# A routed expert network in one chain, with its results added by accumulating DMAs and its layer norm moved beside attention

## Chip, cores and metric

One Trainium2 chip, one core of it, one launch. The metric is device time in microseconds (us). PE is TensorE, DVE VectorE, ACT ScalarE, Pool GpSimd and SP SyncE.

## What is computed

4096 tokens (16 sequences of 256) of width 256 pass through two layers, each a mixing part and a network part, with a residual and a layer norm after each part:

```
x = layernorm(x + timemix(x))              # layer 0: recurrent mixing
x = layernorm(x + routed(x) + sg*shared(x))# layer 0: experts and a shared network
x = layernorm(x + attention(x))            # layer 1
x = layernorm(x + fwht_ffn(x))             # layer 1: hidden -> Hadamard transform -> W2
```

The routed network (E = 16 experts, K = 4 per token, inner width 176):

```
probs = softmax(h @ router_w.T);  top_vals, top_idx = top_k(probs, 4)
top_vals = top_vals / max(sum(top_vals), 1e-9)
y_e = (silu(h @ w_gate_e) * (h @ w_up_e)) @ w_down_e
routed = sum over the token's 4 experts of top_val * y_e
```

In the last network `fwht(hidden) @ W2.T` is computed as `hidden @ fold`, where `fold` is the Hadamard transform of W2: a part across the 128 partitions (a product with a 128x128 sign matrix) and a part across 8 blocks.

## The kernel before

Tokens lie in `x` as 32 tiles of 128 tokens (partitions) by 256 columns. Matrix products are made of three f16 products of high and low halves (`split_matmul`, lines 111 to 113). The stages run one after the other, each in a block of its own that ends when all five engines are through:

1. `load_stage`, `time_mix_stage`: 8 groups of 4 tiles. SP loads the experts' weights in eighths of a group, which Pool splits; after the fifth eighth SP issues ten fills with zeros of the slot tensors, 256 KB each (line 276).
2. `router_stage`: `groups` copies x (Pool half, ACT half), transposes it on PE and forms the logits; Pool waits for one load (`loaded`) before its first copy. Then DVE runs a chain of some 45 `link`s, each waiting for the last: softmax, the four largest of 16, and for each chosen pair of token and expert a slot in a table sorted by expert. PE counts the mask for it (lines 697 and 698). Each expert begins a fresh tile of 128 slots.
3. `feed_forward_stage(..., shared=True)`: the shared network, 8 iterations of 4 tiles. Beside it Pool scatters each token's row (f16 high and low halves, 1 KB) to its four slots with indirect DMAs (line 945). The tokens are in two chains (even and odd tiles), with tensors of their own; each scatter waits for the one before it on its chain.
4. `expert_stage` three times. `even_` runs the 80 slot tiles of chain 0: SP loads a tile of rows 5 ahead (line 1192), PE turns it (line 1221), multiplies with gate and up (expert number read from `k.expert`), turns the hidden, multiplies down; ACT and DVE evict; DVE copies the result to `y` (line 1359), SP stores it to `results` (line 1204). SP issues a tile's load only after the store ahead of it in its program. DVE also works out the weights (`factor_step`) and Pool splits layer 1's weights (line 1485). The body of the loop is 20 tiles. `odd_` does the same for chain 1 and meanwhile gathers (Pool, line 1293) and mixes (DVE, line 1385) the even tokens' four results, with layer norm. `last_` gathers and mixes the odd tokens, 16 tiles, while PE folds W2 (line 1523: 8 x 8 blocks) and SP loads the attention constants and `bias`.
5. `attention_stage`: first constants (Pool), then a prologue (phase A of sequence 0: copy of x, transposes, q, k, v and the row maxima), then 4 groups (`AU`) of 4 sequences. In each sequence 12 units go from PE (scores) to ACT (exponential) to Pool (times `bias`) to PE (values). The layer norm of a group is at its last sequence (`NORM_AT`, `SQRT_AT`, `OUT_AT`). Pool copies x two sequences ahead (`phase_a(n + 2)`).
6. `layer1_network_stage`, 8 groups of 4 tiles, with the folded W2.

## Time and profile before

| | us |
|---|---|
| median of 3 runs (1891.77 to 1894.35) | 1893.31 |
| the profiled execution | 1897.74 |
| its span, first to last instruction | 1895.9 |
| PE busy | 1486.0 (78%) |
| DVE busy | 1124.9 (59%) |
| ACT busy | 805.1 (42%) |
| Pool busy | 727.8 (38%) |

Stage bounds in the span, from the first and last instruction of each: time mixing to 301.8, routing to 369.4, shared network to 601.5, even chain to 813.7, odd chain to 1040.3, `last_` to 1147.8, attention to about 1618, the last network to 1895.9.

How to read the rows: a timeline row gives start and duration in us, the engine, the line, output and inputs by name, how many like instructions were merged (x4), and in brackets how long the engine was idle before it and what released it. "issue" is time in which it waited for nothing that the profile shows. A row of a queue (SPq) is the issue of a DMA; when it lands is in the DMA view. `l_hi` and `l_lo` stand for the weight buffers of both layers. Idle time of an engine that doesn't set the pace costs nothing.

### The profile page before, as it was taken

The page shows a single profiled execution, that of the slowest core. Times are in us where ns is not written, and L with a number is a line of the kernel's source. Part 1 is how long each engine was busy: PE and PEld are TensorE (multiplying, and loading weights), DVE is VectorE, ACT ScalarE, POOL GpSimd, SP SyncE. Part 2 cuts the span into 40 slices and gives each one's busy share as a digit, 9 for nine tenths or more (in the row PEclk, how much of TensorE's full clock was granted, in tenths as well). Part 3 has the DMA queues.
Part 4 walks back from the last instruction along what each step waited for, and adds up shares of the span by engine and source line. Part 5 has one row for each costly group of instructions (what it writes and reads, how often), then busy time and mean ns, then how long its engine had stood idle before and what let it go on. Part 6 is the DMA issues. An engine that isn't in the chain of part 4 may idle for free. (4 is left out here: it accounts for less than half of the span.)

```text
span 1895.9 us, 37968 instructions
## 1 busy us (share of the span) xinstructions
PE 1486.0 (78%) x10883; PEld 977.8 (52%) x10885; DVE 1124.9 (59%) x2397; ACT 805.1 (42%) x1611; POOL 727.8 (38%) x740
## 2 busy tenths in 40 slices
PE   3575754299996899978887604998989897899998
PEld 1232324177775666646665502555556554456565
DVE  3889893765553444446655445676666666355554
ACT  3656553144443444434555002444444444244343
POOL 2454641055553011133221672776766676000000
PEclk9788875599998999989999857999989999899999
DMA  6234340022222344444444430000000000000000
GB/s 219 93 108 155 108 158 2 3 73 77 77 77 78 114 122 123 122 126 137 136 133 127 155 89 6 2 2 1 1 2 1 2 1 1 1 12 23 11 22 23
DMA packets 92754, 129.07 MB, mean 68 GB/s; under 512 B 12416, under 2 KB 72704, under 8 KB 92288
## 3 DMA queue, kind: packets, MB, share of 16 engines
q1 hardware_dynamic: 80384, 94.37, 15.6%
q0 software_dynamic: 12288, 33.57, 5.7%
q8 instruction: 56, 0.92, 0.2%
q14 instruction: 26, 0.21, 0.0%
HBM read 63.67 MB, written 64.23 MB: 67 GB/s over the span
## 5 line engine op out<-in xcount | busy, mean ns | idle before, releaser
L1707 POOL TENSOR_TENSOR moe_lo<-moe_lo,moe_hi 128x512 f32<-128x512 f32 x192 | 245.4, 1295 | 150.9 <-ACT moe_lo L1884 148.9
L1884 ACT ACTIVATE moe_lo<-ps 128x512 f32<-128x512 f32 x192 | 114.4, 596 | 157.2 <-PE ps L1818 154.9
L1931 DVE TENSOR_REDUCE at_top<-ps 128x2 f32<-128x512 f32 (+1 forms) x204 | 130.6, 681 | 68.5 <-PE ps L1772 66.3
L945 POOL DMA_INDIRECT slots<-sh_split,sh_slot x128 | 124.4, 972 | 103.6 <-DMA slots<-sh_split,sh_slot 58.7
L111 PE MATMUL ps<-tm_xhi,l_hi 128*128 128x512 f16 x192 | 79.4, 413 | 65.3 <-POOL tm_xlo L293 65.3
L1813 PE MATMUL ps<-at_q,moe_hi 128*128 128x512 f16 x384 | 115.9, 384 | 8.7 <-issue 7.9
L111 PE MATMUL ps<-ff_xhi,l_hi 128*128 128x512 f16 x256 | 97.8, 382 | 2.4 <-DVE ff_xlo L2175 2.4
L112 PE MATMUL ps<-ff_xhi,l_lo 128*128 128x512 f16 x256 | 97.8, 382 | 0.0
L113 PE MATMUL ps<-ff_xlo,l_hi 128*128 128x512 f16 x256 | 97.8, 382 | 0.0
L2081 POOL COPY ff_xc<-x 128x1024 f32 x9 | 10.3, 1141 | 219.0 <-PE ps L2094 209.9
L2210 DVE TENSOR_TENSOR moe_lo<-moe_hi,ps 128x512 f32<-128x512 f32 x64 | 43.7, 683 | 79.8 <-ACT moe_hi L2154 79.8
L1081 DVE SCALAR_TENSOR_TENSOR sh_hid<-sh_sil,gate,ps 128x176 f32<-128x176 f32 x128 | 50.6, 396 | 64.0 <-ACT sh_sil L1032 63.4
L1818 PEld LDWEIGHTS ps<-at_shift,moe_hi 128*128 128x128 bf16 x768 | 59.6, 99 | 46.3 <-issue 1.7
L111 PE MATMUL ps<-moe_hi,sh_xhi 128*128 128x352 f16 x256 | 81.0, 316 | 1.0 <-DVE sh_xlo L1057 1.0
L112 PE MATMUL ps<-moe_hi,sh_xlo 128*128 128x352 f16 x256 | 80.9, 316 | 0.0
L113 PE MATMUL ps<-moe_lo,sh_xhi 128*128 128x352 f16 x256 | 80.9, 316 | 0.0
L1348 DVE TENSOR_TENSOR even_hid<-even_sil,ps 128x176 f32<-128x176 f32 x82 | 27.7, 338 | 87.8 <-ACT even_sil L1310 87.8
L112 PE MATMUL ps<-tm_xhi,l_lo 128*128 128x512 f16 x192 | 78.1, 407 | 0.0
L113 PE MATMUL ps<-tm_xlo,l_hi 128*128 128x512 f16 x192 | 77.7, 405 | 0.0
L1310 ACT ACTIVATE even_sil<-ps 128x176 f32<-128x176 f32 x82 | 26.0, 317 | 116.9 <-PE ps L113 116.9
L1772 PE MATMUL ps<-moe_hi,at_q 128*128 128x256 f16 (+1 forms) x544 | 75.6, 246 | 0.0
L1731 PE MATMUL ps<-ident,at_xc 128*128 128x128 f32 x72 | 12.2, 294 | 80.8 <-POOL at_xc L1688 78.9
(326 smaller groups left out, 4749.6 us busy)
## 6 DMA issues: line engine op xcount, KB each, us to landing
slots<-x SPq DMA_DIRECT2D x80, 256.0 KB, 3.0
tm_wraw<-in_moe SPq DMA_DIRECT2D x64, 186.0 KB, 2.4
even_xs<-slots SPq DMA_DIRECT2D x85, 128.0 KB, 2.1
odd_xs<-slots SPq DMA_DIRECT2D x85, 128.0 KB, 2.2
results<-even_y SPq DMA_DIRECT2D x80, 128.0 KB, 1.7
results<-odd_y SPq DMA_DIRECT2D x80, 128.0 KB, 1.7
x<-in_x SPq DMA_DIRECT2D x4, 1024.0 KB, 11.0
out<-x SPq DMA_DIRECT2D x8, 512.0 KB, 2.9
```

The lines of the kernel that those rows point to most:

```text
L111: nc.tensor.matmul(out, stationary[0], moving[0], start=first, stop=False, skip_group_check=True)
L112: nc.tensor.matmul(out, stationary[1], moving[0], start=False, stop=False, skip_group_check=True)
L113: return nc.tensor.matmul(out, stationary[0], moving[1], start=False, stop=last, skip_group_check=True)
L945: nc.gpsimd.indirect_dma_start(k.d_slots[c], bass.IndirectOffsetOnAxis(slot[:, u, j:j + 1], 0), split[:, u, :], None).then_inc(scattered[c ...
L1081: nc.vector.scalar_tensor_tensor(out=out, in0=sil[:, bank_of[j], :], scalar=k.gate[:, bass.ds(i * U + u, 1)], in1=upper, op0=ALU.mult, op1 ...
L1707: nc.gpsimd.tensor_tensor(pr[:, v % RING_P, :], ex[:, v % RING_E, :], bias[:, g, t - kt, :, :].rearrange("p r n -> p (r n)"), ALU.mult)\
L1772: last = nc.tensor.matmul(out[:, r, :], q[:, r0 + r, t * P:(t + 1) * P], kh[:, g, 0:nk], start=False, stop=r == heads - 1, skip_group_chec ...
L1813: nc.tensor.matmul(out.rearrange("p (r n) -> p r n", r=REP), keys[e][:, g, kt * P:(kt + 1) * P], q[:, :, t * P:(t + 1) * P], start=e == 0, ...
L1818: last = nc.tensor.matmul(out[:, r * P:(r + 1) * P], pick[:, g, r, :], shift_[:, par, t * P:(t + 1) * P], start=False, stop=r == REP - 1, ...
L1884: nc.scalar.activation(ex[:, v % RING_E, :], ps[:, 3 + v % 2, :], ACT.Exp, scale=SCALE)\
L1931: nc.vector.tensor_reduce(top[:, t, g, r0:r0 + heads], ps[:, 1 + u % 2, :].rearrange("p (r n) -> p r n", r=heads), AX_X, ALU.max).then_inc ...
L2210: nc.vector.tensor_tensor(hid[:, b % 2, :], sil[:, b % 2, :], ps[:, 2 * (b % 2) + 1, :], ALU.mult).then_inc(hid_done.sem, 1)
```

## The change

One chain replaces two. The slot table has 144 tiles of 128 (before: 2 x 80), the loop body 12 tiles (20), loads run 6 ahead (5). A row in it is 1156 bytes: the token's 1 KB and 33 words (`META`): the token's number, its 16 slots by expert and its 16 weights by expert.

- Time mixing: 9 fills of two such row sets per group, and one of 512 KB with zeros for the second accumulator `acc_1`.
- Routing: SP loads the constants, `own`, W2, `had` and the attention constants, and Pool's first copy waits for three of them. DVE works out the weights (from `tot` and `rec`) and fills `meta`. Pool makes W2's part across blocks in three steps of an addition and a subtraction, PE multiplies by the sign matrix ahead of the mask's count, ACT and Pool split the result. W2's halves now lie in layer 0's old weight buffers.
- Shared network: a tile's four scatters are issued without waits between them; two tiles share a semaphore, and a round of two waits for the round before it. SP stores each tile's sum (x plus the shared network) to `acc_0`.
- Experts: one stage. DVE finds a row's weight in its own metadata (`weigh`: three small ops a tile), and the weight is multiplied into the hidden. The 128 result rows are added to their tokens' rows in `acc_0` or `acc_1` in turns by an indirect DMA that accumulates; padding rows go to 128 rows of their own. Each waits for the last on its accumulator. `last_`, the gathers, the mixing, the stores of `results`, `factor_step` and `Layer1Fold` go.
- Attention: for 8 tiles at a time SP loads both accumulators, DVE adds them and takes statistics, ACT normalises into `x`. The first two of the four groups are done in the prologue, the other two in the loop's first two iterations (DVE's and ACT's loops are split in two for that). `bias` is loaded here.

```diff
-CHAINS = 2
-BODY = 20
-LOADS_AHEAD = 5
+META = 1 + 2 * E
+ROW = H + META
+BODY = 12
+SLOT_TILES = -(-((TOK * TOPK + (P - 1) * E) // P) // BODY) * BODY
+LOADS_AHEAD = 6
+ACCS = 2
...
@@ time_mix_stage, sync @@
+                        for m in range(FILLS):
+                            rows = k.d_slots[bass.ds(i * (2 * FILLS * P) + m * 2 * P, 2 * P)]
+                            sp.dma_start(rows.rearrange("(p r) h -> p (r h)", r=2), whole[:, 0:2 * ROW])\
+                                .then_inc(filled, 16)
+                        rows = k.d_acc[1][bass.ds(i * GTOK + P, GTOK)]
+                        sp.dma_start(rows.rearrange("(p r) h -> p (r h)", r=GROUP), zeros).then_inc(filled, 16)
...
@@ router_stage, sync and gpsimd @@
+            sp.dma_start(consts[:, :], k.d_route[:, 0:C_ROUTE - SLOTS_READ]).then_inc(loaded, 16)
+            sp.dma_start(k.own[:, :], k.d_route[:, C_ROUTE - SLOTS_READ:]).then_inc(loaded, 16)
+            sp.dma_start(w2_in, k.d_w2.rearrange("p (b h) -> p b h", h=H)).then_inc(w2_loaded, 16)
+            sp.dma_start(had[:, :], k.d_had).then_inc(w2_loaded, 16)
+            sp.dma_start(k.att_const[:, :], k.d_att).then_inc(loaded, 16)
+            sp.wait_ge(loaded, 48)
...
-            pool.wait_ge(loaded, 16)
+            pool.wait_ge(loaded, 48)
...
+            pool.wait_ge(w2_loaded, 32)
+            wait(pool, transposed, GROUPS)
+            source, out = w2_in, w2_sum
+            for n, h in enumerate((1, 2, 4)):
...
+                nc.gpsimd.tensor_tensor(b[0], a[0], a[1], ALU.add)
+                nc.gpsimd.tensor_tensor(b[1], a[0], a[1], ALU.subtract).then_inc(w2_added, 1)
...
@@ router_stage, tensor, ahead of the mask's count @@
+            wait(pe, lo_done, GROUPS)
+            pe.wait_ge(w2_added, 3)
+            for b in range(W2_BANKS):
+                last = nc.tensor.matmul(ps[:, b, :], had[:, :], whole(w2_sum, b), start=True, stop=True)
+            last.then_inc(w2_folded, 1)
             pe.wait_ge(prepared, 1)
             pe.wait_ge(masked, 1)
...
@@ router_stage, vector, after share @@
+            link(nc.vector.tensor_reduce(tot[:, :], share[:, :, :], AX_X, ALU.add))
+            link(nc.vector.tensor_scalar_max(tot[:, :], tot[:, :], 1e-9))
+            link(nc.vector.reciprocal(rec[:, :], tot[:, :]))
+            meta = k.meta[:, :, :]
+            link(nc.vector.tensor_tensor(meta[:, :, 1 + E:], share[:, :, :], per_expert(rec[:, :]), ALU.mult))
+            link(nc.vector.tensor_copy(meta[:, :, 0], names))
...
@@ shared network, sync and gpsimd @@
+                        sp.wait_ge(summed, i * U + u + 3)
+                        sp.dma_start(k.d_acc[0][bass.ds(i * (U * P) + u * P + P, P)],
+                                     k.x[:, bass.ds(i * (U * H) + u * H, H)]).then_inc(stored, 16)
...
+                    for c in range(PAIR):
+                        for j in range(TOPK):
+                            scatter(i, q, j, c)
+                        earlier = i * (16 * TOPK * PAIR) + (16 * TOPK * PAIR if q else 0)
+                        if c == 0 and not (isinstance(earlier, int) and earlier == 0):
+
+                            pool.wait_ge(scattered[1 - q], earlier)
+                            pool.sem_inc(spread, 1)
...
@@ expert_stage, sync, gpsimd and vector @@
+                    wait(sp, x_turned, n)
+                    wait(sp, weighed, n)
+                    load(n + RING, r)
...
+                    hold(pool, y_done.sem, y_done.after(n), add_waits)
+                    if not (first and s < ACCS):
+
+                        hold(pool, added[s % ACCS], additions(i, s) - 16, add_waits)
+                    nc.gpsimd.indirect_dma_start(k.d_acc[s % ACCS],
+                                                 bass.IndirectOffsetOnAxis(token[:, s:s + 1], 0),
+                                                 y[:, s % YRING, :], None, compute_op=ALU.add)\
+                        .then_inc(added[s % ACCS], 16)
+                    if s == BODY // 2:
+                        prep.split(pool, i)
...
+                    weigh(n + 3, (s + 3) % RING, arrival(i, s + 3), (s + 3) % 2, (s + 3) % BODY)
+                    hidden(n + 2, s % 2, (s + 2) % BODY)
+                    split_lo(n + 1, (s + 1) % 2)
+                    keep(n, i, s, first)
...
@@ attention_stage, sync, gpsimd and vector @@
+                wait(sp, pre_sca, j - 1, "out")
+                for c, out in enumerate((settled, added)):
+                    rows = k.d_acc[c][bass.ds(j * (2 * AU * P) + P, 2 * AU * P)]
+                    sp.dma_start(out, rows.rearrange("(t p) h -> p t h", p=P)).then_inc(pre_loaded, 16)
...
+                if settled_by is not None:
+                    wait(pool, pre_sca, settled_by, "out")
                 nc.gpsimd.tensor_copy(xc[:, :], k.x[:, bass.ds(n * (2 * H), 2 * H)]).then_inc(a_pol.sem, 1)
...
+            SETTLE_AT = {(1, 6): lambda j: settle_sum(j, 0), (1, 8): lambda j: settle_stats(j, 0),
+                         (2, 6): lambda j: settle_sum(j, 1), (2, 8): lambda j: settle_stats(j, 1),
+                         (3, 7): settle_variance, (3, 12): settle_inverse}
+
+            settle_whole(0)
             divide(0, 0)
...
+            settle_whole(1)
```

## Rows read from the trace of the kernel before

**Rows 1.** Windows by stage: stretch, us, busy of PE, PEld, DVE, ACT, POOL; clock, DMA.
```profile
301.80:369.40 67.60, 24.26 (x269) 21.57 (x270) 40.63 (x92) 16.02 (x21) 6.43 (x13) 0.50 0.01 1
...
601.50:813.70 212.20, 188.85 (x1466) 131.35 (x1466) 97.54 (x291) 89.17 (x246) 21.24 (x18) 0.97 0.39 118
813.70:1040.30 226.60, 191.04 (x1466) 132.74 (x1466) 127.69 (x363) 112.17 (x270) 65.41 (x82) 0.96 0.44 133
1040.30:1147.80 107.50, 29.34 (x128) 25.30 (x128) 48.65 (x124) 9.44 (x16) 65.79 (x80) 0.65 0.35 112
```

**Rows 2.** Timeline, start of routing. Columns: start, us, engine and line, operation [idle before].
```profile
302.05 0.34 SPq L650 DMA_DIRECT2D rt_consts<-in_route  x1
...
303.95 0.29 POOL L658 CAST rt_upper<-rt_consts 128x128 bf16<-128x128 f32 x1 [1.15 <-DMA rt_consts<-in_route]
```

**Rows 3.** DMA issues by line: count, KB each, median us from issue to landing.
```profile
even_xs<-slots SPq DMA_DIRECT2D x85, 128.0 KB, 2.1
...
results<-even_y SPq DMA_DIRECT2D x80, 128.0 KB, 1.7
...
moe_hi<-in_bias SPq DMA_DIRECT2D x1, 2048.0 KB, 11.4
...
fold_raw<-in_w SPq DMA_DIRECT2D x1, 1024.0 KB, 5.1
...
att_const<-in_att SPq DMA_DIRECT2D x1, 384.5 KB, 5.8
```

**Rows 4.** Timeline, routing: DVE's first link, and PE's count of the mask.
```profile
338.91 0.69 DVE L751 TENSOR_REDUCE rt_top<-rt_logit 128x32 f32<-128x512 f32 x1
...
353.08 0.63 PE L698 MATMUL ps<-rt_mask,rt_ones 128*128 128x512 bf16 x1 [16.04 <-DVE rt_mask L782]
```

**Rows 5.** Tile views (count, min/median/max ns) and lines of `last_` (busy, mean ns).
```profile
L1946 DVE TENSOR_TENSOR at_turned<-at_turned,at_rec x34: 418/553/1184, 1156.1 to 1607.8; 128x256 f32<-128x256 f32 x34
...
L1485 POOL TENSOR_TENSOR l_lo<-l_raw,l_hi x8: 1725/1734/1740, 609.3 to 792.8; 128x816 f32 x8
...
L1523 PE MATMUL ps<-fold_raw,fold_had 128*128 128x256 f32 x128 | 29.3, 393 | 9.0 <-DMA fold_raw<-in_w 9.0
```

**Rows 6.** Timeline, end of the shared network.
```profile
591.60 0.42 DVE L1099 TENSOR_TENSOR x<-ps,x 128x256 f32 x1 [0.92 <-PE ps L113]
...
597.51 0.97 POOL L945 DMA_INDIRECT slots<-sh_split,sh_slot  x1 [0.96 <-DMA slots<-sh_split,sh_slot]
```

**Rows 7.** Timeline, Pool's scatters; chains alternate.
```profile
385.96 0.97 POOL L945 DMA_INDIRECT slots<-sh_split,sh_slot  x1 [1.58 <-DMA slots<-sh_split,sh_slot]
387.23 0.97 POOL L945 DMA_INDIRECT slots<-sh_split,sh_slot  x1 [0.30 <-issue]
389.16 0.97 POOL L945 DMA_INDIRECT slots<-sh_split,sh_slot  x1 [0.95 <-DMA slots<-sh_split,sh_slot]
```

**Rows 8.** Timeline, experts: first eviction, PE's loop return, an odd tile with mixing.
```profile
613.25 0.41 DVE L1359 COPY even_y<-ps 128x256 f32<-128x256 f32 x1
...
712.81 0.40 PE L1221 MATMUL ps<-even_ident,even_xs 128*128 128x128 f16 x4 [1.97 <-issue]
...
1020.06 0.41 DVE L1359 COPY odd_y<-ps 128x256 f32<-128x256 f32 x1
...
1021.01 0.48 DVE L1385 SCALAR_TENSOR_TENSOR odd_res<-odd_got,weight,odd_res 128x256 f32<-128x256 f32 x1
...
1022.37 0.41 DVE L1359 COPY odd_y<-ps 128x256 f32<-128x256 f32 x1
```

**Rows 9.** Timeline, attention's start and group end; normalising ops of time mixing.
```profile
1158.48 0.69 DVE L1912 TENSOR_TENSOR at_xlo<-ps,at_xhi 128x512 f16<-128x512 f32 x1 [1.23 <-ACT at_xhi L1842]
...
297.01 1.41 DVE L488 BATCH_NORM_STATS2 tm_end_st<-tm_res 128x6 f32<-128x256 f32 x4
...
299.72 2.07 ACT L396 ACTIVATE x<-tm_res,tm_end_shift,tm_end_rstd 128x256 f32<-128x256 f32 x4 [0.44 <-DVE tm_end_shift L499]
...
1285.17 1.28 ACT L1884 ACT_TABLE_LOAD   x1 [4.58 <-PE ps L1818]
```

More of the change, by code:

```diff
@@ L720, in _ @@
             nc.scalar.activation(gate[:, :], gate[:, :], ACT.Exp).then_inc(exps, 1)
+            act.wait_ge(w2_folded, 1)
+            for b in range(W2_BANKS):
+                nc.scalar.activation(w2_in.rearrange("p (b c) h -> p b (c h)", c=2)[:, b, :], ps[:, b, :], ACT.Copy)
+                nc.scalar.activation(whole(k.w2_hi, b), ps[:, b, :], ACT.Copy).then_inc(w2_hi, 1)
         @block.vector
@@ L1173, in expert_stage @@
[L1173 to L1183 removed]
+        rows = sb("rows", [P, RING, ROW], I32)
+        xs = rows[:, :, 0:H].bitcast(F16)
+        xt = sb("xt", [P, 2, 2, KT, P], F16)
+        ident = sb("ident", [P, P], F16)
+        sil = sb("sil", [P, 2, I_MOE])
@@ new lines, in arrival, with additions, _, load @@
+        def arrival(i, s):
+            return i * (16 * BODY // RING) + 16 * (s // RING + 1)
+        def additions(i, s):
+            return i * (16 * BODY // ACCS) + 16 * (s // ACCS + 1)
+        @block.sync
+        def _(sp):
+            def load(n, r):
+                sp.dma_start(rows[:, r, :], k.d_slots[bass.ds(n * P, P)]).then_inc(loaded[r], 16)
+            for r in range(RING):
+                load(r, r)
+            with sp.Fori(0, ITERS) as i:
+                for s in range(BODY):
+                    n, r = i * BODY + s, s % RING
+                    if s == 0:
+                        prep.load(sp, i)
+                    wait(sp, x_turned, n)
+                    wait(sp, weighed, n)
+                    load(n + RING, r)
+            for r in range(RING):
+                sp.wait_ge(loaded[r], 16 * (SLOT_TILES // RING + 1))
@@ new lines, in _, with body @@
+            nc.gpsimd.memset(hid[:, :, I_MOE:], 0.0)
+            nc.gpsimd.tensor_copy(ident[:, :], k.ident[:, :]).then_inc(prepared, 1)
+            prep.start(pool)
+            def body(i, first=False):
+                for s in range(BODY):
+                    n = i * BODY + s
+                    hold(pool, y_done.sem, y_done.after(n), add_waits)
[7 more added lines that the diff above has]
+                        prep.split(pool, i)
@@ L1299, in _ @@
+            body(0, first=True)
+            with pool.Fori(1, ITERS) as i:
+                body(i)
+            for c in range(ACCS):
+                pool.wait_ge(added[c], 16 * SLOT_TILES // ACCS)
+                pool.sem_inc(add_waits, 1)
         @block.scalar
@@ L1354, in split_lo, with keep @@
                                         ALU.subtract).then_inc(h_lo.sem, 1)
-            def keep(n, par, r, turn):
+            def keep(n, i, s, first):
                 wait(dve, down_done, n)
-                dve.wait_ge(stored[r], turn)
-                nc.vector.tensor_copy(y[:, r, :], ps[:, 6 + par, 0:H]).then_inc(y_done.sem, 1)
-            if chain is not None:
-                for c in (hid_done, h_lo, y_done):
-                    c.start(dve)
-                for r in range(RING):
-                    dve.sem_inc(stored[r], 16)
-                hidden(0, 0)
-                hidden(1, 1)
-                split_lo(0, 0)
@@ L1457, in _ @@
-            if fold:
-                fold.split_lo(dve)
+                if not (first and s < YRING):
+                    dve.wait_ge(added[s % ACCS], additions(i, s) - 16 * (YRING // ACCS))
+                nc.vector.tensor_copy(y[:, s % YRING, :], ps[:, 6 + s % 2, 0:H]).then_inc(y_done.sem, 1)
+            for c in (hid_done, h_lo, y_done, masked, weighed):
+                c.start(dve)
+            for n in range(3):
+                weigh(n, n, 16, n % 2, n)
+            hidden(0, 0, 0)
@@ L1870, in root, with settle_root, settle_out @@
                     .then_inc(norm_sca.sem, 1)
+            def settle_root(j):
+                wait(act, pre_vec, j, "mv")
+                nc.scalar.activation(pre_std[:, :], pre_mv[:, :, 1], ACT.Sqrt, bias=k.eps[:, 0:1])\
+                    .then_inc(pre_sca.sem, 1)
+            def settle_out(j):
+                wait(act, pre_vec, j, "shift")
+                for t in range(2 * AU):
+                    last = nc.scalar.activation(k.x[:, bass.ds(j * (2 * AU * H) + t * H, H)], settled[:, t, :],
+                                                ACT.Identity, scale=pre_rstd[:, t:t + 1], bias=pre_shift[:, t:t + 1])
+                last.then_inc(pre_sca.sem, 1)
+            settle_root(0)
+            settle_out(0)
             split_hi(0, 0)
@@ L1985, in normalise @@
                 last.then_inc(norm_vec.sem, 1)
-            with dve.Fori(0, SEQS // AU) as i:
+            for i, settle in settle_loops(dve):
                 for s in range(AU):
@@ L2357 @@
         "vecs": cols(*[a[A + n].reshape(KT, P).T for n in vec_names]),
-        "route": cols(upper, steps, np.arange(P, dtype=f32)),
+        "route": cols(upper, steps, names, lane, lane + P, own),
         "moe": cols(rows(gate_up), rows(down)),
```

676 lines of the change are left out of this document (280 added, 396 removed).

## The prediction

> **What bounds the kernel now.** I read the stage windows first [rows 1]: they show where the time lies. Routing takes 67.6 us, the experts' even chain 212.2, the odd chain 226.6, and the `last_` stage 107.5, in which PE is busy for 29 us. Then I read the timeline of each stage's two ends, for what a stage waits for before it starts and after its work is done, and the tile-to-tile distance inside the chains. In a chain one tile is 2.31 us from one eviction to the next [rows 8], and PE's return to the top of its 20-tile loop adds 1.97 us in which nothing that the profile shows is waited for. Both chains are at PE's pace. `last_` is at Pool's: 64 gathers, four to a tile, with little beside them. Attention is at PE's pace too, with short waits between the engines.
>
> **The change, part by part** (sum made against the profiled execution: span 1895.9 us, its time 1897.74, which is 4.4 over the median of 1893.31).
>
> Time mixing: as many fills are issued by SP per group (10), but 3.2 MB in place of 2.6 MB. They lie under DVE's work, which sets this stage's end, and Pool, which takes the weights behind them, waits for DVE in each group. I take 0 (0 to 5 if the weights' copies come late to Pool's split).
>
> Routing, start: Pool's first copy waited for one 72 KB load, issued at 302.05 and used at 303.95 [rows 2]. It now waits for three loads, of which the attention constants stand in SP's queue behind W2's 1 MB. In the kernel before the same two, in the same order, took 5.1 us and 5.8 us from issue [rows 3]. With W2 issued third, at about 302.9, and the constants two issues later, at 303.8, they land near 309.4. PE, ACT and DVE all wait for Pool's first copy, so this is 309.4 - 303.95 = **+5.4**.
>
> Routing, DVE's chain: five links are added (a reduce at 0.69 [rows 4], a multiply of the same 512 columns, and three ops of 32 columns at some 0.25, an estimate from the 0.69) and one in the expert list: **+2.5**. The fold of W2 is now beside it: six Pool additions of 1024 columns. The nearest Pool row has 816 columns at 1734 ns [rows 5], so 6 x 2.2 = 13 us, from the last transposes on: just the 13 us in which DVE goes from the logits to the mask. PE then folds with four f32 matmuls of 512 columns before it may count the mask. The 256-column ones lasted 393 ns in `last_` [rows 5]; twice the columns, and the routing's clock of 0.50 (1.2 GHz) [rows 1], make up to 4 x 1.6 = 6.4. PE used to idle 16 us there [rows 4], and DVE's own extra links, which come before it needs the count, cover the rest, so I take 0; with that cover gone it is up to 4. The split of the fold on ACT and Pool hides under DVE's 17 us behind the mask. What isn't hidden is a collision: DVE's multiply `at_turned` has a minimum of 418 ns and a maximum of 1184 [rows 5], beside Pool's multiplies of 1.3 us in attention. Some eight of DVE's routing ops read two SBUF tensors; I price half a Pool op for each of the six, **+6** (0 to 13). The Trainium skill's SBUF page, section "Who interferes with whom", says that a VectorE instruction with two SBUF inputs and a GpSimd one that reads SBUF exclude each other for a whole instruction; by that rule it would be the upper end, 13, and the median 1770. The trace agrees in kind, with 1184 against 418 ns.
> Routing: +14.
>
> Shared network: its DVE ended at 592.0 but Pool's last scatter began at 597.5, since each scatter waited for the one before it on its chain [rows 6]. Now only rounds wait. Pool needs four scatters of 0.97 + 0.3 us [rows 7] for a tile, 5.1 against the stage's (592.0 - 369.4) / 32 = 7.0, so it keeps up. What is late next is SP's new store of the last sum to `acc_0`: 592.0 + 0.4 issue + 1.7 to 2 landing [rows 3, 6]. The stage ends near 594.7 in place of 601.5: **-6.8**. A 33-column copy on DVE per tile (0.2) lies under PE.
>
> Experts: 160 tiles become 144. From the stage's start to the first eviction 11.7 us (601.5 to 613.25) [rows 8]. Then 143 steps: 131 at 2.31 and 12 loop returns at 2.31 + 2.0 to 3.0, say 4.6: 303 + 55 = 358. The 12-tile body returns to its top more often; against that SP's loads no longer queue behind stores that wait for evictions. After the last eviction come Pool's accumulating DMA and its landing (one round, 4.5 by (a) below) and 1.5 for the stage's end. In sum 375 against 212.2 + 226.6 = 438.8: **-63**. DVE gets three small ops per tile, at most 0.8 us in sum. It can carry them: in the odd chain it did two mixing ops of 0.48 in a tile and the tile was 2.31 all the same [rows 8]. This needs that the additions keep up, see the first rival.
> `last_` and its mixing go whole: **-107.5** [rows 1].
>
> Attention: the norm comes before it. Start: two loads of 1 MB from the accumulators (one took 5.1; the 2 MB of `bias` 11.4 behind 1.5 MB; so 8.4) [rows 3], issued at +0.4. Then DVE's two sums of 1024 columns at 1.25, eight statistics (four took 1.41), 1.8 for variance and inverse with ACT's root, and eight ACT normalisations (four took 2.07) [rows 9]: 0.4 + 8.4 + 2.5 + 2.8 + 2.3 + 4.2 = 20.6, and 2.7 for copy, transposes and the first split: `at_xlo` starts at +23.3, where it started at 1158.48 - 1147.8 = 10.7. **+12.6**. Before the loop the same comes once more, its load hidden: 5.3 + 2.1 + 4.2 = 11.6, ahead of ACT's first exponential, of which PE can hide a little: **+11.5**. In the loop two of four groups carry a further one: DVE +6.5 us a group, ACT +4.2 between the last exponential and the next. ACT idles there 4.6 us now [rows 9], but the inverse stands behind DVE's normalising of eight tiles, so I take 3.7 a group, and 1.6 for the sums amid PE's maxima: **+9**. Attention: +33 (20 to 50).
>
> Sum: 14 - 6.8 - 63 - 107.5 + 33 = -130. Median 1893.3 - 130 = **1763**.
>
> **The rivals.**
> (a) *The additions pace the experts.* The trace of before shows no accumulating DMA. Pool must wait for the last one on the same accumulator; two accumulators give two tiles per round. Below 2 x 2.5 = 5.0 us a round is hidden. The nearest rows are the scatters: on one chain 3.20 us from issue to issue [rows 7]. An addition reads its rows from HBM too; the load of 128 KB lands in 2.1, the store in 1.7 [rows 3], so at least 3.2 and at most 3.2 + 2.1 = 5.3, if read and write don't overlap at all, and 5.6 if Pool also takes 0.3 longer to issue one. I take 4.5, since read and write should partly overlap. At 5.6 the experts take 143 x 2.8 = 400 instead of 358: 1805.
> (b) *The additions eat the gain.* The same place, with a price from which it is a loss: 130 us over 143 tiles is 0.9 more than 2.5, so a round of 6.8 us. At 7.5 us a round: 143 x 3.75 = 536, 178 more, 1941. Twice the scatter's round would be 6.4, so this needs an addition that costs over two scatters. Slower than before.
> (c) *The norm costs more beside attention than I say*: if each statistic op in the loop holds PE (2 x 6.5) and both prologues take half as much again (+12), 1788.
> (d) *The norm and the collision are nearly hidden*, attention +20 and routing +8: 1744.
> The same rows are computed, and removing `last_` alone is 107.5 us with nothing that PE could do beside it, so "no effect" is only a chance crossing of (b).
>
> **How the numbers follow.** Forecast 0.55, (a) 0.22, (c) 0.10, (d) 0.09, (b) 0.03, near-zero by chance 0.01. The range 1738 to 1812 takes in (a) at 5.6, (c) and (d); what is out is a round over 5.8 us (0.10), part of (d)'s tail and (b). A measurement of this kernel tells 0.2% (about 4 us) from no change. Faster 0.96, same 0.01, slower 0.03.
>
> **What would show it.** Routing starts its first Pool copy near 309; DVE's link from logits to mask is 19 us, not 13. Pool's last scatter is done before the last store. Evictions in the experts stand 2.31 apart with a jump each 12; Pool waits for `y`, not for a DMA; a wait for the accumulator's DMA in each tile is (a). The experts last 375 us, and `at_xlo` starts 23 us into attention's stage. Wrong would be: a round of additions above 5 us, DVE late in a tile, or attention groups whose period grows by more than 6 us.

## The result, and the profile after

| | before | after |
|---|---|---|
| median of 4 runs each, one chip | 1892.54 (1890.56 to 1894.35) | 1785.97 (1784.83 to 1786.79) |
| ratio, 95% interval | | 0.9437 (0.942 to 0.9453) |
| span of the profiled execution | 1895.9 | 1783.8 |
| PE busy | 1486.0 | 1425.9 |
| Pool busy | 727.8 | 847.5 |

The change is worth 106.6 us by the medians; the forecast was 130. The windows by stage of the changed kernel, which answer to [rows 1] (stretch, us, busy of PE, PEld, DVE, ACT, POOL; clock, DMA): time mixing, routing, shared network, experts, attention up to the last `at_shift`, the rest.

```profile
0.00:302.40 302.40, 173.39 (x832) 86.74 (x833) 235.48 (x298) 156.80 (x207) 135.78 (x156) 0.83 0.46 146
302.40:385.70 83.30, 30.71 (x277) 24.09 (x278) 51.31 (x98) 20.16 (x30) 27.26 (x25) 0.52 0.06 21
385.70:611.40 225.70, 213.00 (x1602) 160.69 (x1602) 129.26 (x417) 105.04 (x297) 124.85 (x130) 0.98 0.29 103
611.40:997.40 386.00, 335.78 (x2618) 233.91 (x2618) 223.27 (x876) 158.62 (x438) 246.83 (x170) 0.97 0.66 115
997.40:1487.30 489.90, 403.65 (x3473) 258.90 (x3474) 323.38 (x642) 221.09 (x422) 297.47 (x248) 0.93 0.07 23
1487.30:1783.80 296.50, 269.37 (x1649) 163.16 (x1647) 149.35 (x283) 114.14 (x170) 15.29 (x13) 0.96 0.04 15
```

Against the same bounds before (the last `at_shift` of attention stood at 1599.6):

| stage | before | after | moved | forecast |
|---|---|---|---|---|
| time mixing | 301.8 | 302.4 | +0.6 | 0 |
| routing | 67.6 | 83.3 | +15.7 | +14 |
| shared network | 232.1 | 225.7 | -6.4 | -6.8 |
| experts | 438.8 | 386.0 | -52.8 | -63 |
| `last_` | 107.5 | none | -107.5 | -107.5 |
| attention, to the last `at_shift` | 451.8 | 489.9 | +38.1 | +33 |
| rest | 296.3 | 296.5 | +0.2 | 0 |
| sum | 1895.9 | 1783.8 | -112.1 | -130 |

So the experts gave 10 us less than I said, and attention took 5 more. Where in the experts: first eviction to last took 362.5 us (forecast 358), and from the last eviction to the next stage 11.5 (forecast 6).

The timeline of routing shows the terms one by one.

```profile
309.82 0.29 POOL L681 CAST rt_upper<-rt_consts 128x128 bf16<-128x128 f32 x1 [5.94 <-DMA att_const<-in_att]
...
342.50 2.34 POOL L695 TENSOR_TENSOR rt_xc<-l_hi 128x1024 f32<-128x1024 f32 x1 [6.76 <-PE ps L715]
344.80 2.34 POOL L696 TENSOR_TENSOR rt_xc<-l_hi 128x1024 f32<-128x1024 f32 x1
...
344.83 0.69 DVE L798 TENSOR_REDUCE rt_top<-rt_logit 128x32 f32<-128x512 f32 x1
345.55 2.14 DVE L799 TENSOR_TENSOR rt_prob<-rt_logit,rt_top 128x512 f32<-128x512 f32 x1
347.73 2.21 DVE L801 TENSOR_SCALAR rt_gate<-rt_logit 128x32 f32<-128x32 f32 x1
...
362.92 1.29 DVE L829 CAST rt_mask<-l_lo 128x512 bf16<-128x512 f32 x1
...
364.57 0.38 PE L741 MATMUL ps<-rt_mask,rt_ones 128*128 128x512 bf16 x1 [0.48 <-DVE rt_mask L829]
```

Pool's first copy is at 309.82 where it was at 303.95 [rows 2]; 0.6 of that is the later start. From DVE's first link to the mask it is 18.1 us, against 12.4 before. L799 lasts 2.14 us beside Pool's 2.34, and L801, an operation of 32 columns, 2.21. PE stood idle for 0.48 us before it counted the mask: its own products for the fold were done in time.

### The profile page after: what moved, and what is told of

Its sections match the earlier page's. It is cut to its first block and busy times, and to the rows that moved or that the text cites. A ratio compares the mean times of both kernels' runs of the same rounds, so it can differ in the third digit from the quotient of the medians.

```text
span 1783.8 us, 36815 instructions
## 1 busy us (share of the span) xinstructions
PE 1425.9 (80%) x10449; PEld 927.5 (52%) x10451; DVE 1112.1 (62%) x2613; ACT 775.9 (43%) x1562; POOL 847.5 (48%) x742
## 5 line engine op out<-in xcount | busy, mean ns | idle before, releaser
L1647 POOL TENSOR_TENSOR moe_lo<-moe_lo,moe_hi 128x512 f32<-128x512 f32 x192 | 249.2, 1314 | 170.8 <-ACT moe_lo L1842 169.2
L1323 POOL DMA_INDIRECT acc<-ex_y,ex_token x144 | 223.9, 1555 | 132.3 <-DVE ex_y L1403 72.3
L1000 POOL DMA_INDIRECT slots<-sh_rows,sh_slot x128 | 124.3, 971 | 96.4 <-DVE sh_slot L1126 64.9
L1348 ACT ACTIVATE ex_sil<-ps 128x176 f32<-128x176 f32 x146 | 46.4, 318 | 211.1 <-PE ps L115 207.2
L1753 PE MATMUL ps<-at_q,moe_hi 128*128 128x512 f16 x384 | 117.7, 389 | 18.1 <-ACT moe_lo L1842 9.1
L1390 DVE SCALAR_TENSOR_TENSOR ex_hid<-ex_sil,ex_weight,ps 128x176 f32<-128x176 f32 x146 | 58.0, 397 | 89.7 <-ACT ex_sil L1348 89.6
L113 PE MATMUL ps<-moe_hi,ex_xt 128*128 x292 | 93.9, 321 | 0.4 <-ACT ex_xt L1342 0.3
L1396 DVE TENSOR_TENSOR ex_hlo<-ps,ex_hhi 128x256 f16<-128x256 f32 x145 | 61.6, 425 | 52.0 <-ACT ex_hhi L1353 51.2
L115 PE MATMUL ps<-moe_lo,ex_xt 128*128 x292 | 93.0, 318 | 0.0
L114 PE MATMUL ps<-moe_hi,ex_xt 128*128 x292 | 92.8, 318 | 0.0
L1342 ACT ACTIVATE ex_xt<-ps 128x512 f16<-128x512 f32 x147 | 86.9, 592 | 7.2 <-PE ps L1257 7.0
L1257 PE MATMUL ps<-ex_ident,ex_rows 128*128 128x128 f16 x588 | 57.8, 222 | 39.3 <-issue 21.7
```

Of the source, the lines that this page charges most:

```text
L113: nc.tensor.matmul(out, stationary[0], moving[0], start=first, stop=False, skip_group_check=True)
L114: nc.tensor.matmul(out, stationary[1], moving[0], start=False, stop=False, skip_group_check=True)
L115: return nc.tensor.matmul(out, stationary[0], moving[1], start=False, stop=last, skip_group_check=True)
L1000: nc.gpsimd.indirect_dma_start(k.d_slots, bass.IndirectOffsetOnAxis(slot[:, u, j:j + 1], 0), rows[:, u, :], None).then_inc(scattered[q], 16)
L1323: nc.gpsimd.indirect_dma_start(k.d_acc[s % ACCS], bass.IndirectOffsetOnAxis(token[:, s:s + 1], 0), y[:, s % YRING, :], None, compute_op=AL ...
L1342: nc.scalar.activation(xt[:, par, :, :, :].rearrange("p a m t -> p (a m t)"), ps[:, par, :], ACT.Copy).then_inc(x_copied.sem, 1)
```

## Experiments

All ratios are to the kernel before, run on the same chip; the changed kernel stands at 0.9437 (0.942 to 0.9453). Stage lengths are from the profile of each run and are finer than the medians: the intervals of experiments 1, 5, 6, 7 and 9 overlap that of the changed kernel, so there the reading rests on the stages of one profiled execution each. A stage that an edit doesn't touch can differ by 4 us between executions, as the evictions of the experts do (360.8 to 365.1).

**1. Waiting for the routing constants alone** (`late_consts`).

```diff
-            sp.dma_start(k.own[:, :], k.d_route[:, C_ROUTE - SLOTS_READ:]).then_inc(loaded, 16)
+            sp.dma_start(k.own[:, :], k.d_route[:, C_ROUTE - SLOTS_READ:]).then_inc(later, 16)
...
-            sp.dma_start(k.att_const[:, :], k.d_att).then_inc(loaded, 16)
-            sp.wait_ge(loaded, 48)
+            sp.dma_start(k.att_const[:, :], k.d_att).then_inc(later, 16)
+            sp.wait_ge(later, 32)
...
-            pool.wait_ge(loaded, 48)
+            pool.wait_ge(loaded, 16)
```

> Only the wait is changed: Pool's first copy in the routing stage waits for the 97 KB of routing constants alone; the expert offsets and the attention constants are waited for at the end of the stage. If the start of routing is set by the landing of the attention constants, the first copy moves from 309.8 to about 305.2 us and the kernel loses 4.6 us: 1781.4. If something else is as late (the transfer of W2 slows the constants, or PE has its own wait there), the first copy moves but the stage doesn't shorten: 1785 to 1786.

Measured 1783.14, ratio 0.9411 (0.9395 to 0.9427). The timeline of this kernel, whose constants were issued at 300.62:

```profile
302.64 0.29 POOL L682 CAST rt_upper<-rt_consts 128x128 bf16<-128x128 f32 x1 [0.80 <-DMA rt_consts<-in_route]
```

That is 2.0 us from the issue; in the changed kernel it is 7.1. The way from the issue to the start of the experts is 303.0 us against 309.0. In the other executions with the wait this way took 307.8 to 309.4. The wait was on the path and cost its whole length.

**2. Routing without W2's fold** (`no_fold`): Pool's `w2_added` steps, PE's products with `had` and the split's subtractions are cut.

> W2's fold is left out of the routing stage (Pool's six additions and four subtractions, PE's four products); ACT only copies W2, so the last network multiplies with an unfolded W2. Theory: DVE's chain is longer because Pool reads SBUF beside it. Then the way from the first link to the mask falls from 18.1 us to 12.4 as before the change, some 2 us more go behind the mask, and the stage is 75.5 us and not 83.3: 1778.2. Rival: the collision is small and the chain is longer by its added links alone; then the way to the mask stays near 18 and the kernel is at 1785. Second rival: PE's products ahead of the count are on the path, then the gain lies between the mask and the first copy of the count.

Measured 1777.78, ratio 0.9384 (0.9365 to 0.9403). Its timeline, DVE's links from the first to the mask:

```profile
342.63 0.69 DVE L780 TENSOR_REDUCE rt_top<-rt_logit 128x32 f32<-128x512 f32 x1
343.35 0.69 DVE L781 TENSOR_TENSOR rt_prob<-rt_logit,rt_top 128x512 f32<-128x512 f32 x1
344.07 0.18 DVE L783 TENSOR_SCALAR rt_gate<-rt_logit 128x32 f32<-128x32 f32 x1
...
355.03 1.28 DVE L811 CAST rt_mask<-l_lo 128x512 bf16<-128x512 f32 x1
```

12.4 us again, and from the mask to ACT's first copy of the shared network 22.4 instead of 24.6 (before the change 20.0). So the collision costs 5.7 + 2.2 = 7.9 us, and the added links 2.4 (22.4 - 20.0). With 5.3 for the wait, the 15.7 of routing are accounted for (5.3 + 7.9 + 2.4 = 15.6). PE's products cost nothing: in the changed kernel they ran from 357.39 to some 364.1, and DVE read the count only at 371.21, without a wait. The 2.2 behind the mask fall where Pool makes its four subtractions for the split (5.8 us from 365.36).

The Trainium skill ("SBUF — State Buffer", section "Who interferes with whom") has a VectorE instruction with two SBUF inputs and a GpSimd one that reads SBUF exclude each other for a whole instruction; the trace agrees for L799 (2.14 against 0.69 us). But only four of DVE's operations before the mask were lengthened, by 1.0 to 2.0 us; the reduce L803 (0.69) and the 32 MAX8 (2.54) kept their length beside Pool's additions. So 7.9 is nearer to my 6 than to the 13 of every instruction excluded.

**3. Plain writes in place of accumulating ones** (`plain_scatter`).

```diff
-                                                 y[:, s % YRING, :], None, compute_op=ALU.add)\
+                                                 y[:, s % YRING, :], None)\
```

> The experts' indirect DMA writes its rows and doesn't accumulate, so tokens keep one of their results. Theory: with the additions Pool and the landing are just at the pace of PE (rounds of 4.5 to 5.9 us against 4.6 for two tiles), so that DVE waits for y in the last bodies and the stage ends 11.5 us after the last eviction. Plain, Pool issues in 0.97 and not 1.55 us and a row lands in under 3 us: the last eviction comes 5 us earlier, the tail is 6 us, the stage 376 in place of 386, 1776 in all. Rival: PE alone sets the pace, and only the tail is shorter by the landing, 2 us: 1784.

Measured 1775.93, ratio 0.937 (0.9351 to 0.9389). First to last eviction 359.8 us against 362.5, the tail 7.0 against 12.0 (to SP's first load of the next stage), the stage 378.5 against 386.2. So accumulation costs some 8 us, most of it behind the last eviction. The steady pace in the bodies is not the additions': without them it is 2.7 us less in 362, and in seven profiled executions with the changed kernel's own code for this stage it was 360.8 to 365.1.

**4. The round alone** (`one_chain`): one accumulator for all tiles (`s % ACCS` becomes 0), each addition waiting for the last.

> All additions go to one accumulator, each waiting for the last (the other stays zero). This measures the round by itself, the dearest unknown of the prediction: nothing else can hide in it. If the round is 4.55 us, as the last additions of the changed kernel have it (984.03, 988.58 and 986.60, 991.15), the 144 take 655 us and the kernel 286 us longer: 2072. By the bounds of the prediction, 3.2 us would be 1880 and 5.6 us 2225. Rival: if a round in which nothing else waits is only the landing of 3.8 us, 1966.

Measured 2087.18 against 1894.13 before, in one run. Its timeline on Pool:

```profile
800.52 1.55 POOL L1324 DMA_INDIRECT acc<-ex_y,ex_token  x1 [2.98 <-DVE ex_y L1404]
804.98 1.55 POOL L1324 DMA_INDIRECT acc<-ex_y,ex_token  x1 [2.91 <-DVE ex_y L1404]
...
1279.39 1.55 POOL L1324 DMA_INDIRECT acc<-ex_y,ex_token  x1 [2.93 <-DVE ex_y L1404]
1283.82 1.55 POOL L1324 DMA_INDIRECT acc<-ex_y,ex_token  x1 [2.88 <-DMA acc<-ex_y,ex_token]
1288.27 1.55 POOL L1324 DMA_INDIRECT acc<-ex_y,ex_token  x1 [2.90 <-DMA acc<-ex_y,ex_token]
```

That is 4.46 us from addition to addition (the next two are 4.56 and 4.57); over the stage 657.6 / 143 = 4.60. The releaser that the profile names, an eviction of DVE's, is that of a later tile, itself freed by the same landing: the last two additions start behind the last eviction (1278.62), have none to wait for, and are 4.43 and 4.45 apart. The prediction took 4.5 between bounds of 3.2 and 5.6. It also shows what a second accumulator is worth in this kernel: some 300 us.

**5. Layer 1's weights split in two pieces** (`split_halves`): Pool's copy at tile 3 and its subtraction at tile 8 of each body.

> Pool's splitting of layer 1's weights in the experts' stage (a copy and a subtraction, 2.4 us at one tile of each body) is taken apart: the copy at tile 3, the subtraction at tile 8. Theory: the 2.4 us make the rounds of 5.6 to 6.1 us from which Pool falls behind; in halves no round is over 5.2, Pool doesn't lag behind the evictions by more than 1.5 us in the last bodies, the tail falls from 11.5 to about 8.5 us, and DVE's 4.5 us of waits for y go: -7, 1779. Rival: the rounds are at 4.6 to 4.8 late in the stage without any split, so that Pool can't catch up: -1 to 0, 1785.

Measured 1784.04, ratio 0.9415 (0.9397 to 0.9433). Evictions 361.9, tail 10.6: 2 us, not 7, and no more than two executions of one code can differ. Shorter pieces don't help enough. The view of the additions in the changed kernel says how much Pool waited in all (us, times): ahead of 26 of the 144 it was the DMA two additions earlier that it waited for.

```profile
  DVE ex_y L1403: 72.3, 53
  issue: 30.0, 65
  DMA acc<-ex_y,ex_token: 30.0, 26
...
DMA to landing us min/median/max: 3.6/3.8/5.2
```

**6. The split given to ACT and DVE** (`split_act`): ACT copies at tile 6 of a body, DVE subtracts at tile 7, Pool does only additions.

> The splitting of layer 1's weights in the experts' stage goes from Pool to ACT (the copy) and DVE (the subtraction), so that Pool only issues additions. Theory: the additions and the split together are Pool's 2.53 us a tile (four rounds of 4.6, one of 5.6, one of 6.3 for twelve tiles), at PE's own 2.55; with the additions alone Pool needs 2.3, the rounds stay at 4.6, Pool doesn't fall behind, DVE no longer waits for y (4.5 us), and the stage ends 7.5 us after the last eviction and not 12: -8, 1778. Rival: the work that ACT and DVE take over delays the tiles in which it lies (0.6 us each of twelve): -2, 1784.

Measured 1783.96, ratio 0.9424 (0.94 to 0.9448). The ends of the two kernels on Pool, first the changed kernel's, then this one's:

```profile
986.60 1.55 POOL L1323 DMA_INDIRECT acc<-ex_y,ex_token  x1 [1.01 <-DVE ex_y L1403]
988.58 1.55 POOL L1323 DMA_INDIRECT acc<-ex_y,ex_token  x1 [0.44 <-issue]
991.15 1.55 POOL L1323 DMA_INDIRECT acc<-ex_y,ex_token  x1 [1.02 <-DMA acc<-ex_y,ex_token]
997.81 0.31 POOL L1612 MEMSET at_top<- 128x256 f32 x1 [5.12 <-POOLq L1189]
```

```profile
984.60 1.55 POOL L1323 DMA_INDIRECT acc<-ex_y,ex_token  x1 [0.86 <-issue]
986.99 1.55 POOL L1323 DMA_INDIRECT acc<-ex_y,ex_token  x1 [0.84 <-DVE ex_y L1403]
993.62 0.31 POOL L1618 MEMSET at_top<- 128x256 f32 x1 [5.08 <-POOLq L1189]
```

From the last addition to the next stage it is 6.6 us in both. But the changed kernel's last eviction was at 985.91 and its addition 5.2 us later; here it is 1.3 us later. The tail is 8.0 instead of 12.0; the evictions take 363.6, no less. The gain is the 4 us of backlog and nothing else, and the medians don't show it beyond their intervals. DVE's waits for `y` (4.5 us in the changed kernel) are gone, and the evictions are no sooner for it: PE was the later of the two.

**7. A body of 24 tiles** (`body24`), weights split at tiles 6 and 18.

> The experts' loop body is 24 tiles and not 12; layer 1's weights are loaded and split twice a body, at tiles 6 and 18, as often as before. Theory: each return of PE to the top of the loop costs 2.0 us of issue, eleven of them; five remain, so -12, but Pool is nearly at the limit (five rounds of 4.6 and one of 5.9 for 12 tiles are 28.9 us against 29.9 for PE), and can give back a little: first to last eviction 352 instead of 362.5, 1776. Rival: Pool takes over as the bound entirely (2.41 us a tile): 345 plus a longer tail, 1777, with DVE waiting for y in most bodies. Second rival: a longer body costs its gain in fetched code: 1786.

Measured 1791.4, ratio 0.9452 (0.9437 to 0.9468): nothing gained. First to last eviction 366.5. What DVE and Pool waited for in the experts' stage of this kernel (us, times, longest):

```profile
POOL acc L1323 <- DVE ex_y L1403: 97.1, 75, 12.6
DVE ex_y L1403 <- DMA acc<-ex_y,ex_token: 78.0, 67, 4.1
```

DVE waited 4.5 us for a free `y` with twelve-tile bodies and 78.0 here. The second outcome is the one that came: with six returns of PE fewer, Pool's additions and its split are the bound. Its rounds were 4.6 us beside 5.6 and over 6 where the split lies, and once all four `y` were taken, every addition was late. At twelve tiles the two paces are nearly equal, with PE's returns to catch up in: in the changed kernel an addition starts 1.4 us behind its eviction over the first sixty tiles, and the distance then grows to 5.2.

**8. Norms of three groups left out** (`one_settle`).

> Of the sums and norms ahead of attention only that of the first of the four groups is done; the other three are left out, in the prologue and in the loop, so their tokens go into attention with x as the shared network left it. The two loops of DVE and ACT are one again. Theory: a group's norm in the loop costs 5.5 us (periods 26.7, 26.8, 25.6 and 33.8 against 25.4 three times and 31.2), the second one in the prologue 10.5: -21.5, 1764.5. Rival: part of the loop's cost is that the loops of DVE and ACT are split in two, and the periods at the group bounds stay; then the prologue's 10.5 go and under 11 in the loop.

Measured 1765.81, ratio 0.9322 (0.9303 to 0.934). The first exponential is at 44.0 us of the stage, not 55.1. The loop, from the second `at_shift` to the last, is 405.2 us against 411.7 in the changed kernel and 399.0 before. So 6.5 us of the loop's +12.7 are the norms, and 6.2 are something else; that the total came so near to the expected 1764.5 is in part luck. The loops of DVE and ACT are one again here, so their splitting isn't it. The distances at the bounds of a group tell which: 33.5, 33.8 and 33.2 us here, without a norm, and 31.2, 32.2 and 30.8 before.

**9. Moving the code of PE's loop** (`pad12`).

```diff
+            for _ in range(12):
+                nc.tensor.matmul(ps[:, 5, 0:64], eye, eye[:, 0:64], start=True, stop=True)
             with pe.Fori(0, SEQS // AU) as i:
```

> Twelve small products of 64 columns that nobody reads are put ahead of PE's loop in attention, to move the place at which the loop's code begins; nothing in the loop is changed. In the kernel before PE pauses once at its return (2.90 us of issue); in the changed one it pauses a second time after two of the first four products with the shifts (2.35 us of issue), also where no norm is done in the loop. Theory: that is where the code lies (a second piece of code has to come in right behind the first), so the pad takes the second pause away: the period at a group's bound goes from 33.2 to 34.8 back by some 2 us, three times, -6: 1780. Rival: the pause is a wait of the work itself that the profile doesn't name, and stays: 1786.

Measured 1786.23, ratio 0.944 (0.942 to 0.9461). PE at the first bound of the changed kernel, then of this one:

```profile
1161.38 1.03 PE L1753 MATMUL ps<-at_q,moe_hi 128*128 128x512 f16 x2 [2.89 <-issue]
1162.21 0.42 PE L1758 MATMUL ps<-at_shift,moe_hi 128*128 128x128 bf16 x2
1164.43 0.37 PE L1758 MATMUL ps<-at_shift,moe_hi 128*128 128x128 bf16 x2 [1.80 <-issue]
```

```profile
1160.49 0.60 PE L1755 MATMUL ps<-at_q,moe_hi 128*128 128x512 f16 x2 [2.75 <-issue]
1160.93 0.59 PE L1760 MATMUL ps<-at_shift,moe_hi 128*128 128x128 bf16 x4
```

The second pause is gone with nothing changed in the loop, and it is gone in `body24` and `no_fold` too, whose attention is untouched but whose code lies elsewhere. So it comes from where the loop's code lies. The Trainium skill ("Runtime: NRT & Kernel Launch", section "Instruction fetch mechanics") says that a taken branch to code outside a window of two pages makes the sequencer fetch it before it goes on. The trace agrees with a pause at each return (2.6 to 2.9 us in the changed kernel), but doesn't show the fetch; that the second pause, a few instructions on, is a fetch as well is argued and not shown.

The kernel was no faster, though: the bounds were 36.1, 35.0 and 32.0 us, against 33.8, 34.8 and 32.7 in the changed kernel. At the first bound ACT's first exponential comes 13.1 us after the `at_shift` ahead of it in both: the pause had been lying beside another wait. PE, no longer paused, ran into a wait for ACT a little later (2.36 us, up to 1170.79), and behind it the granted clock fell a second time. Windows of the changed kernel, then of this one (the last three numbers: clock, DMA share, GB/s):

```profile
1170.00:1174.00 4.00, 3.33 (x29) 2.02 (x28) 3.73 (x8) 2.90 (x6) 2.01 (x2) 1.00 1.09 354
1174.00:1178.00 4.00, 4.00 (x37) 2.01 (x36) 2.87 (x5) 1.82 (x3) 4.00 (x4) 1.00 0.06 19
```

```profile
1170.00:1174.00 4.00, 2.50 (x14) 1.44 (x15) 3.80 (x7) 1.82 (x4) 3.19 (x3) 0.65 0.95 303
1174.00:1178.00 4.00, 4.00 (x23) 2.46 (x21) 2.79 (x5) 1.23 (x2) 2.16 (x3) 0.50 0.00 0
```

In the four us before, PE had been busy for 2.06 with the pad and for 4.00 without. At 0.50 (1.2 GHz) two products with `at_q` take 1.06 us, at 1.00 (2.4 GHz) 0.59. From the product at 1170.79 to PE's next product with `at_v` it is 7.6 us, against 4.9 for the same work in the changed kernel: this is where the first bound grew by 2.3 us. `body24` has the same second fall, and a first bound of 36.1.

**10. The inverse ahead of the normalising, with the pad** (`swap_pad`). The changed kernel's ACT at the first bound shows the other wait:

```profile
1162.36 4.04 ACT L1820 ACTIVATE x<-moe_lo,at_pre_shift,at_pre_rstd 128x256 f32 x8 [3.65 <-DVE at_pre_shift L1949]
1166.42 1.28 ACT L1842 ACT_TABLE_LOAD   x1
1167.71 0.60 ACT L1842 ACTIVATE moe_lo<-ps 128x512 f32<-128x512 f32 x1
```

ACT idles 3.65 us for a shift that DVE works out behind 3.5 us of normalising. The edit, in DVE's loop:

```diff
+                        if settle and (s, v) in SETTLE_AT:
+                            SETTLE_AT[s, v](i + FIRST)
                         if s == AU - 1 and v == OUT_AT:
                             normalise(i, 2 * AU)
-                        if settle and (s, v) in SETTLE_AT:
-                            SETTLE_AT[s, v](i + FIRST)
```

> The pad of twelve small products, and in the last sequence of a group DVE finds the inverse and shift of the next norm (0.4 us) ahead of normalising eight tiles (3.5 us) and not behind it. Theory: at the bound of a group with a norm PE is back at 1160.5, but ACT's first exponential comes at 1166.95, at the end of one line: DVE's normalising, inverse, ACT's eight normalisations (4.04), its table (1.28). With the order turned ACT begins 3.5 us earlier, and with the pad PE has no second pause: the two bounds go from 36.1 and 35.0 (pad alone) to 32.5, the third stays at 32: -6 against the pad alone, 1780. Rival: ACT is held by something else (the root, or the copy of the last values), and the bounds stay at 34 to 36: 1786.

Measured 1778.04, ratio 0.9391 (0.9375 to 0.9408). The same place:

```profile
1159.74 0.61 ACT L1806 ACTIVATE at_ohi<-moe_lo 128x512 f16<-128x512 f32 x1
1160.42 4.04 ACT L1822 ACTIVATE x<-moe_lo,at_pre_shift,at_pre_rstd 128x256 f32 x8
1164.69 1.28 ACT L1844 ACT_TABLE_LOAD   x1 [0.23 <-PE ps L1760]
```

ACT's eight normalisations now fill the time in which PE returns, and the bounds are 31.8, 31.1 and 30.4 us, as before the change. The loop is 403.7 us. The new order without the pad wasn't run; without any norm but with the second pause the bounds were still 33.2 to 33.8 (8), so alone it should give about 1 us, an estimate. What is left of the norms is 2 x 2.9 us inside the groups (26.7, 26.8 and 25.6 against 25.4 three times).

**11. The start of attention in halves** (`quick_settle`).

> The start of attention is rearranged: the first group's accumulators are loaded and normalised in two halves of four tiles, so that sequence 0 begins after the first half; ACT's table of the root is loaded ahead by a root of a constant; half of the second group's sum and statistics is done ahead of DVE's wait for x of sequence 1. Theory: at the start everything is in one line, so -3.4 for the smaller load, -2.6 for the other half's sum and statistics, -1.0 of ACT's normalising, -1.3 for the table: the first split of x comes 15 us after the start of the stage and not 23.5; the second settling is 2.5 us shorter. In all -11: 1775. Rival: the halves of the load land together, and the other half's work stands in the way of q, k and v: -4, 1782.

Measured 1780.3, ratio 0.9399 (0.9383 to 0.9414). The first split of x starts at 18.0 us of the stage (changed kernel 23.5), the first exponential at 48.1 (55.1): 7 of the 11. The timeline of DVE at the start of its attention names what was late next:

```profile
1003.27 0.91 DVE L1893 MEMSET ps<- 128x1024 f32 x1 [3.22 <-POOL at_cst L1628]
1004.33 1.22 DVE L1958 TENSOR_TENSOR moe_lo<-moe_lo 128x1024 f32<-128x1024 f32 x1
```

The first half of the rows had landed, but DVE was still waiting for Pool's constants. The rival was wrong in its place (the halves did not land together) and near in its price.

**12. All that helped** (`best`).

> What helped, together: only the routing constants are waited for (-5.4), layer 1's weights are split by ACT and DVE (-3.7, the tail of the experts' stage), the start of attention in halves with the table loaded ahead and half of the second settling earlier (-7), the inverse ahead of the normalising, and the pad (-6 together). If they add up, 22 us less than the changed kernel: 1764. Rival: the start of attention and the pad's place work on the same waits, and the code of the other engines is moved too, so that new second pauses come up: 1770.

Measured 1755.97 (median of 6), ratio 0.9273 (0.926 to 0.9286): by the ratios 0.9826 of the changed kernel, 31 us less, where the parts promised 22. In its profiled execution (1764.03, the longest of the six, 21.6 us less in span than the changed kernel's): from the issue of the routing constants to the experts 303.0 us (309.0), tail of the experts 7.8 (12.0), first exponential 47.6 us into attention (55.1), loop 403.9 (411.7), bounds 31.1, 30.7 and 31.8. The evictions took 366.4 us (362.5) there, which eats the tail's gain; the code of that loop is that of experiment 6, with 363.6. The other five executions were 4 to 9 us shorter than the profiled one, and in which stage wasn't seen. The second pause of PE is absent in the whole loop.

## Why the prediction was right, and where it was off

- **Direction and main terms.** `last_` went whole; the one chain at PE's pace, the additions hidden under it but for a queue at the end, the shorter end of the shared network (-6.4 for -6.8) and the price of the norms beside attention came as said. The measured time is inside the range, 23 us above the forecast.
- **The base.** Of these 23 us 4.4 are no mechanism. I made the sum against an execution of 1897.74 us and took it off a median of 1893.31. The changed kernel's profiled execution (1785.59) lay at its median, so the spans moved by 112.1 and the medians by 106.6. Which stage of the first execution held the 4.4 us isn't known.
- **Routing, +14 for +15.7.** The wait was forecast at 5.4 and came at 5.3, the links at 2.5 and 2.4, the collision at 6 and 7.9. Pool's six additions made 5.7 of this; the other 2.2 are beside its four subtractions, of which I had said that they hide behind the mask. PE's products were covered, as taken. Experiments 1 and 2 show each.
- **Experts, the pace: "131 at 2.31 and 12 loop returns".** There are 11 returns (twelve bodies), and a return step was 4.3 rather than 4.6: 8 us less for the returns than I counted, of which one more plain step takes back 2.3. But 2.31 was read in a smooth stretch. The steps within a body took (362.5 - 11 x 4.3) / 132 = 2.39. The trace of before had this in its bodies of 20 tiles:

```profile
660.90:711.50 50.60, 46.53 (x360) 32.60 (x360) 24.27 (x74) 21.64 (x60) 5.20 (x4) 0.97 0.40 119
711.50:760.80 49.30, 45.36 (x360) 31.59 (x360) 24.04 (x74) 21.64 (x60) 5.19 (x4) 1.00 0.42 123
760.80:811.00 50.20, 46.45 (x360) 32.52 (x360) 24.11 (x73) 21.64 (x60) 5.19 (x4) 0.97 0.40 121
```

  That is a mean of 50.0, less 4.3 for the return, over 19 steps: 2.41. The odd chain, of which I wrote that a tile was 2.31 all the same, had a mean of 2.60 inside its bodies: every tenth step was 4.00 us, where ACT loads a table twice (1.28 us each) for the norm's root. With the 2.41 of the even chain the sum is 132 x 2.41 + 47 = 365, against 362.5 measured. Plain writes (experiment 3) and a Pool without the split (6) hardly change the sum, so it isn't the additions. In the changed kernel PE waited for these, between 620 and 985 us:

```profile
PE ps L1257 <- issue: 21.7, 13, 2.1
PE ps L1257 <- ACT ex_xt L1342: 6.4, 23, 0.4
```

  The first is the loop's return. The second, for ACT's copy of the turned rows, is 6.4 / 132 = 0.05 us a step, more than half of what lies between 2.31 and 2.39.

- **Experts, the tail: "one round, 4.5, and 1.5 for the stage's end".** 11.5 us came. From the start of the last addition to the next stage it is 6.6, and 5.2 of backlog lie between the last eviction and that start: I had priced an addition but not the queue ahead of it, which Pool's split of the weights builds up (6). By the measure of experiment 6 it is 12.0 with the queue and 8.0 without; of the rest, 1.3 is the way from an eviction to its addition, for which the sum had no term.
- **The additions, rival (a).** The round is 4.55, taken as 4.5 (4). But "below 5.0 a round is hidden" left out what else Pool does: with a split of 2.4 us in twelve tiles its rounds are up to 6 us, and the margin was used up. (a) didn't decide the time at a body of 12, and does at 24 (7).
- **Attention, +33 for +38.1.** Start +13.3 (12.6 forecast; ACT's table, 1.28 us, was left out, while the sum has 2.3 where the text has 1.8 for variance and inverse), second settling +10.5 (11.5). From the first exponential to the next `at_shift` +1.6, to 22.6 us, a distance of 21.5 to 22.6 in the executions with this attention. The loop +12.7 for "+9". I had seen that "the inverse stands behind DVE's normalising" and put 3.7 on a group; in the changed kernel it is 2.9 inside a group and 2.6 at its bound, 5.5. The second pause of PE isn't in any step of the prediction: at the third bound, where there is no norm, it adds some 2 us (32.7 to 34.0 in the executions with it, 30.4 to 32.0 in those without), and in the other two it lies beside the norm. Experiments 8 to 10 take these apart.

## What to carry over

Take the pace of a loop from whole bodies, hiccups and return included, not from its smoothest steps; and sum against the same execution whose time you start from. When work is moved onto an engine that is idle, count all that the engine has to do per round: an addition of 4.55 us hid easily under two tiles, but not beside 2.4 us of other work, and the queue that this leaves is paid behind the last tile. A short operation that another engine waits for belongs ahead of a long one that nobody waits for, and a pause that is taken away gains nothing while a second wait lies beside it: here the pad alone gained nothing, and the two together 8 us. A wait that only moves into the middle of PE's work can even cost more than the pause did, as the granted clock fell behind it.

## What the runs showed of the hardware

- An accumulating indirect DMA of 128 rows of 1 KB holds Pool for 1.55 us (a scatter 0.97) and lands 3.8 us after its start (3.6 to 5.2; the scatters of the kernel before 2.4); one after the other they run every 4.4 to 4.6 us.
- PE can pause twice at the return of attention's loop, 2.2 to 3.2 and then 1.5 to 2.4 us, and whether there is a second pause depends on where the loop's code lies.
- PE's granted clock was at 0.50 for some us behind each of these returns, and with the pad it fell to 0.50 again behind a wait of 2.36 us.
- Pool's additions of 1024 columns lengthened even a DVE operation of 32 columns from 0.18 to 2.21 us, while DVE's reduce (0.69) and MAX8 (2.54) kept their length beside them.
